# Deformable 3x3 convolution: one ring wait on GpSimd for each step of three gathers

**Profiler page.** How to read it: one execution, slowest core, us unless ns; L and a number is a source line. 1 busy time by engine, 2 the same in 40 slices (tenths; PEclk the granted TensorE clock), 3 DMA queues, 4 the chain that set the end, 5 groups by cost and what they waited for, 6 DMA issues and landing times.

```text
span 3915.4 us, 63471 instructions
## 1 busy us (share of the span) xinstructions
PE 3551.5 (91%) x14830; PEld 2243.7 (57%) x14830; DVE 3164.4 (81%) x8651; ACT 2209.1 (56%) x4273; POOL 2812.5 (72%) x2600
## 2 busy tenths in 40 slices
PE   8999898998999889999899998998999888888888
PEld 6665565655655556565565565655655555555555
DVE  4588787877878778778788787877978888888887
ACT  4466564655556556555555565655656555555555
POOL 0477777777777778777777777777777776776775
PEclk9999999999999999999999999999999999999999
DMA  8799999999999999999999999999999999999997
GB/s 286 257 403 410 410 364 387 404 392 403 392 386 409 359 410 373 401 391 401 396 396 389 410 388 380 409 381 409 389 410 411 409 409 398 395 393 404 395 397 310
DMA packets 456643, 1518.82 MB, mean 388 GB/s; under 512 B 48729, under 2 KB 74329, under 8 KB 456025
## 3 DMA queue, kind: packets, MB, share of 16 engines
q0 software_dynamic: 373248, 1359.12, 88.0%
q1 hardware_dynamic: 83060, 156.79, 11.2%
HBM read 1399.51 MB, written 115.62 MB: 387 GB/s over the span
## 4 chain that ended last, share of the span: by engine, by line
issue 29%; DMA 28%; PE 24%; POOL 9%; DVE 6%; ACT 2%; POOLq 1%; SPq 1%; DVEq 0%; ACTq 0%
DMA corners<-corner_table,idx_cur 28%; PE acc L740 15%; POOL corners L371 9%; DVE val L589 4%; PE vt L729 3%; DVE corners L580 2%; PE zo L696 1%; PE zo L811 1%; PE acc L811 1%; PE xt L696 1%; ACT val L418 1%; POOLq L369 1%; ACT val_c L425 0%; DMA corner_table<-trow 0%; PE vt L798 0%
## 5 line engine op out<-in xcount | busy, mean ns | idle before, releaser
L371 POOL DMA_INDIRECT corners<-corner_table,idx_cur x2592 | 2810.5, 1084 | 1071.0 <-issue 805.7
L740 PE MATMUL acc<-val_c,w_cko 128*128 128x384 f32 x6912 | 2457.5, 501 | 7.9 <-ACT val_c L425 7.9
L580 DVE SCALAR_TENSOR_TENSOR corners<-corners,wts_cur 128x512 f32<-128x512 f32 x2592 | 1925.7, 743 | 442.5 <-DMA corners<-corner_table,idx_cur 251.4
L740 PEld LDWEIGHTS acc<-val_c,w_cko 128*128 128x128 f32 x6912 | 1292.3, 196 | 753.1 <-issue 77.5
L418 ACT ACTIVATE val<-corners,wts_cur 128x256 f32<-128x256 f32 x2592 | 1233.7, 507 | 825.6 <-DVE corners L580 673.7
L589 DVE SCALAR_TENSOR_TENSOR val<-corners,wts_cur,val 128x256 f32<-128x256 f32 x2592 | 1237.1, 477 | 201.2 <-ACT val L418 200.6
L729 PE MATMUL vt<-ident,val 128*128 128x128 f32 x5184 | 824.8, 282 | 331.1 <-DVE val L589 329.0
L425 ACT COPY val_c<-vt 128x768 f32<-128x768 f32 x864 | 689.8, 798 | 585.9 <-PE vt L729 583.4
L729 PEld LDWEIGHTS vt<-ident,val 128*128 128x128 f32 x5184 | 608.8, 143 | 678.2 <-DVE val L589 464.6
L595 DVE MEMSET breath<- 128x16 f32 x2592 | 186.6, 72 | 0.0
L430 ACT ACTIVATE out_sb<-acc,bn_bias,bn_scale 128x384 f32<-128x384 f32 x96 | 64.1, 667 | 198.9 <-PE acc L740 198.8
(11 more groups left out here) (76 smaller groups left out, 765.0 us busy)
## 6 DMA issues: line engine op xcount, KB each, us to landing
corner_table<-trow SPq DMA_DIRECT2D x48, 1536.0 KB, 14.1
corners<-corner_table,idx_cur POOLq DMA_INDIRECT x2592, 12.3
out<-out_sb SPq DMA_DIRECT2D x96, 384.0 KB, 8.7
xbuf<-in_x SPq DMA_DIRECT2D x60, 384.0 KB, 7.6
corners<-in_x SPq DMA_DIRECT2D x12, 768.0 KB, 9.8
xbuf<-in_x SPq DMA_DIRECT2D x3, 864.0 KB, 11.3
trow<-in_L_conv_w SPq DMA_DIRECT2D x2, 1152.0 KB, 12.0
xbuf<-in_x SPq DMA_DIRECT2D x3, 672.0 KB
```

The lines of the kernel that those rows point to most:

```text
L371: nc.gpsimd.indirect_dma_start(out=corners[:, slot, j, :], out_offset=None, in_=tables[m], in_offset=bass.IndirectOffsetOnAxis(ap=idx_cur[ ...
L580: nc.vector.scalar_tensor_tensor(rows[:, :, 0, :], rows[:, :, 1, :], wts_cur[par][:, col:col + 1], rows[:, :, 0, :], ALU.mult, ALU.add).th ...
L740: mm = nc.tensor.matmul(acc[oh][:, 0:GPIX], w_cko[:, half * TAPS + tap, oh * P:(oh + 1) * P], val_c[s % 2][:, half, :], start=(tap == 0 an ...
```

**Starting point.**

| what | value |
|---|---|
| median of 3 runs | 3920.05 us |
| the profiled execution's own time | 3917.99 us |
| its span | 3915.4 us |
| mean granted TensorE clock | 0.969 |
| PE busy (L740: 2457.5 us) | 3551.5 us (91%) |
| DVE busy | 3164.4 us (81%) |
| ACT busy | 2209.1 us (56%) |
| POOL (GpSimd) busy | 2812.5 us (72%) |
| moved by DMA | 1518.82 MB, mean 388 GB/s |

**Computes.**

```python
om = _conv3x3(x, w_off) + b_off[None, :, None, None]
off_x, off_y, mask = om[:, 0:K], om[:, K:2 * K], jax.nn.sigmoid(om[:, 2 * K:3 * K])
sy = off_y + ky[None, :, None, None] + gy[None]
sx = off_x + kx[None, :, None, None] + gx[None]
val = jax.vmap(_bilinear_sample)(x, sy, sx) * mask[:, None]   # 4 corners, weighted
out = jnp.einsum('nckhw,ock->nohw', val, w.reshape(COUT, CIN, K))
out = relu(out * inv[None, :, None, None] + (beta - mean * inv)[None, :, None, None])
```

**Patch.** The wait on `mixed`, and the count on `let_go` behind it, stand once ahead of the three gathers of a step and no longer ahead of each of them. The one wait has the value that the wait of the third tile had.

```diff
                             if m == 0 and par == 0 and s < RING:
                                 pool.wait_ge(z_ready, min(2 * (2 * s + 3), 2 * BPI))
+                            pool.wait_ge(mixed, b * (TRIPLES * TRI) + (TRI * s + TRI))
+                            pool.sem_inc(let_go, 1)
                             for j in range(TRI):
                                 col = (TRI * h + j) * TAPS + tap
 
-                                pool.wait_ge(mixed, b * (TRIPLES * TRI) + (TRI * s + j + 1))
-                                pool.sem_inc(let_go, 1)
                                 nc.gpsimd.indirect_dma_start(
                                     out=corners[:, slot, j, :], out_offset=None,
                                     in_=tables[m],
                                     in_offset=bass.IndirectOffsetOnAxis(ap=idx_cur[par][:, col:col + 1], axis=0),
                                 ).then_inc(gathered[slot][j], 16)
```

**Forecast.** The gathers' DMA was taken to bound the stretch, at about 410 GB/s. Of some 130 us possible by catching up after pauses, about a sixth, 20 us, was counted on, giving 3900 us, range 3840 to 3965 us.

**Effect.** Run time went up by 0.51%.

The kernel takes 3937.90 us with the change (median of 15 runs, 3927.21 to 3959.12), beside 3918.43 us before it (median of 15, 3911.27 to 3931.76). The ratio is 1.0051, with a 95% interval of 1.0037 to 1.0065: slower by half a per cent, some 20 us. The profiled execution took 3959.12 us (span 3957.3 us) and is the longest of the 15. Its trace therefore serves to find the place and the kind of the loss; sizes are taken from the timed runs.

What follows compares the result with a forecast made beforehand.

Steps and rivals of the forecast that it cites:

- slightly better odds for faster than for unchanged: Whole kernel: chance 0.38 of faster by over 0.5%, 0.36 of within 0.5%, 0.26 of slower by over 0.5%.
- The DMA bounds the steady flow, and nine queued gathers cover a shallower ring there: Steady gathers: DMA needs 1.28 us each, GpSimd 1.24 us; a ring up to two places shallower costs nothing.
- Half of the 0.30 us gap between gathers goes away: GpSimd between gathers: removed waits and counts lie in the gap; about 0.15 us saved on 1,728 of 2,592 gathers.
- The assumed 260 us of GpSimd's time: GpSimd's own time saved, 0.15 x 1,728; most becomes ring waiting or DMA back pressure, off the path.
- come through as 20 us: Catching up after pauses: bound 3.5%, some 130 us, from 396 to 410 GB/s; about a sixth counted on.
- Pauses each cost the DMA two tiles more, 120 or 60 us: Full-ring pauses: DMA idle 2.5 us longer each; 24, plus as many after late gathers, 48 costing 120 us.
- 4020 and 3980 us: Kernel times if pauses eat the gain: about 4020 with both kinds of pause, 3980 with only the first kind.

**Why the prediction was wrong.**

The prediction was 3900 us with slightly better odds for faster than for unchanged; the kernel went from 3918.43 to 3937.90 us (1.0051, 1.0037 to 1.0065).

The main cause of the loss: the first gather of a step waits for the third tile of the ring step that it overwrites, and GpSimd's long pauses fall on just such gathers. Once a pair of blocks, while the next image is being prepared, ScalarE stops for about 8.9 us, the ring of gathered tiles fills and GpSimd pauses. In the pause looked at closely it starts again 2.4 us later after the change, by two of the blends ("mixes") with which VectorE gives places back, and the DMA queue nearly runs out meanwhile: 153 GB/s in 3 us, where the lowest 3 us at the same point before were 377. Averaged over the 15 stops, the DMA moves 320 GB/s instead of 397 from 3 to 12 us after ScalarE goes on. A shorter stop of VectorE some 10 us earlier makes a pause too, which grew from 0.75 to 2.66 us; what each of the two costs was not separated. With the late release put only into the 8 of 36 steps around the pauses the kernel took 3936.71 us, the whole loss; with it in the other 28 steps alone, 3915.17 us beside 3914.69, no loss.

- **The DMA bounds the steady flow, and nine queued gathers cover a shallower ring there: right, as far as the runs show.** The best slices reach 409 to 411 GB/s in both kernels, and making the ring shallower in the 28 steps away from the pauses cost nothing (ratio 1.0001).
- **Half of the 0.30 us gap between gathers goes away: wrong.** This is the step that failed. The gap was read as the time of the wait and the count; without either it is 0.30 us as before. The assumed 260 us of GpSimd's time were 0, so nothing was there to come through as 20 us. With all three waits put back, but each for the third tile, the kernel took 3938.62 us, as slow as with one. The Trainium skill, "Perfetto Trace Analysis", section "DMA Instruction — SWDGE (GPSIMD)", has the sequencer ready to decode the next instruction as soon as it has pushed a DMA into the wait queue, before the DMA's descriptors are generated. If so, a wait that is already met could be passed while an earlier gather still runs. The unchanged gap agrees with that; whether this is the reason was not tried.
- **Pauses each cost the DMA two tiles more, 120 or 60 us: the mechanism was right, its size was not.** This was put forward as the strongest way to a slower kernel. Restarting two tiles later is what happened (2.4 us against the 2.5 us forecast). ScalarE stops 15 times in the trace and not 24, and not every microsecond reaches the end: if all of the 20 us falls there, it is 1.3 us each time. Together that is a third of the 60 us that were forecast for one loss of 2.5 us in each of 24 pairs. The traces show where some of it goes: 30 to 60 us behind the stop VectorE waits 3.4 us a pair longer for gathers, but 2.0 us less for ScalarE. The two times given for this case, 4020 and 3980 us, also start from different sums: 3900 + 120 and 3920 + 60.
- **What tipped the forecast to the wrong side:** the pause stood in a row of the trace before, the saving did not. The trace showed that 0.30 us lie between two gathers, not what they are made of.

**What to carry to other kernels.**

A wait that is met long before it is reached may cost nothing, so do not count a gap as a saving before some run shows it shorter without the wait. The grain at which a ring's places are given back mattered here only around the pauses in which the producer stops for a full ring, and not at each of those: in the last 12 blocks GpSimd pauses for 4.9 us and nothing was lost. Find the pauses, see which place of a step they fall on, and keep the early release there. A queue that is deep enough on average (a dozen microseconds here) may be only just deep enough for the longest stop of a consumer (8.9 us and the way back), and then two places are what it lacks.

**What was not expected of the hardware.**

- The gap between two gathers of GpSimd is 0.30 us with and without a wait and a count in it, and half of the gathers take 0.93 to 0.97 us. In the trace before, 70 of 2,592 take more than 2 us, the longest 9.57 us; what holds them was not tried. The Trainium skill, "Perfetto Trace Analysis", section "DMA Instruction — SWDGE (GPSIMD)", says that the profile ends such an instruction when its descriptors are written and not when its data has moved. The trace agrees: 0.97 us of instruction in the median, but a median of 12.3 us (before) and 13.9 us (after) from issue to landing.
- ScalarE stands still for up to 9.1 us, once for each turn of one of its loops: 11 times and 98.8 us between 1000 and 3000 us before the change. Between 3000 and 3850 us, in the loop over the last blocks, it does not once. VectorE has stops of up to 5.0 us, in that last stretch too. The trace has packets of the instruction queue during them, as it has at other times, and what the engines wait for was not tried.
- The DMA kept 410 GB/s right through such a stop of ScalarE, fed by gathers already queued (the mean of the last 9 us of all 15 stops is 410 GB/s in both traces), and fell to 153 GB/s for 3 us when the next gather started 2.4 us later.
